# Recurrence step with two halves in three pairs of update banks, delta of one half between the adds of the other, keys and last queries in one stationary, and masks built by ACT

## The edit

Each half now has one set of heads for all batches. The stationary of a retrieval matmul holds 16 columns of keys of this step and 16 of queries of the last step, so one group of four matmuls gives the retrieved values and the answers, and the answer matmuls, their PSUM bank and their copies by ACT are gone. The masked result holds both, in a ring of 16 steps: key rows are the delta of the update, query rows are what is stored. The keys are turned with the queries beside them (two transposes a step for one before), and ACT zeroes the query rows while it copies. The two retrievals of a step share one PSUM bank. The updates have three pairs of banks: the first pieces of both halves share one pair, the second pieces have a pair each. VectorE's order in a step becomes delta 0, add 0.0, delta 1, add 0.1, add 1.0, add 1.1. The masked keys and queries are built by ACT, with 20 operations in 16 steps, one at a time after a tanh of a half, and no longer by VectorE. TensorE retrieves for the next half right after each update. State is kept once and not in two slots.

```diff
-CG = G // NC
-CW = CG * RV
 TCH = 16
 PCH = 32
 PARTS = 3
 BLK = 8
-GRP = 4
+GRP = 2
...
+    TL = 4
+    XW = B // TL * RV
+    PW = 2 * XW
+    PIECES = HH * 2
+    GROUPS = SR // GRP
+    KQ_LD, DV_LD = 16 * 2, 16 * (1 + PARTS * NC)
...
-        sum_parts = sb("rc_sum_parts", [PARTS * PC, PC], BF16)
-        kb, qb = sb("rc_kb", [P, 2, BLK, P]), sb("rc_qb", [P, 2, BLK, P])
-        kt = sb("rc_kt", [P, 2, GRP, P])
-        state = sb("rc_state", [P, 2, NC, CW])
-        faded, arg = sb("rc_faded", [P, NC, CW]), sb("rc_arg", [P, NC, CW])
-        delta = sb("rc_delta", [P, 2, CW])
-        ring = sb("rc_ring", [P, 2, BLK, CW])
+        sum_parts = sb("rc_sum_parts", [PARTS * PC, 2, PC], BF16)
+        kq = sb("rc_kq", [P, SR, HH * TL, 2, J, J])
+        kt = sb("rc_kt", [P, 2, GRP, HH, P])
+        state = sb("rc_state", [P, HH, 2, PW])
+        faded, arg = sb("rc_faded", [P, HH, 2, PW]), sb("rc_arg", [P, HH, 2, PW])
+        delta = sb("rc_delta", [P, 2, BLK, HH, XW])
         ident = sb("rc_ident", [P, P])
         neg_head, one_head = sb("rc_neg_head", [P, J]), sb("rc_one_head", [P, J])
-        own4, neg_own = sb("rc_own4", [P, NC, CG]), sb("rc_neg_own", [P, CG])
+        own8, own, key_rows = sb("rc_own8", [P, TL, 2, J]), sb("rc_own", [P, J]), sb("rc_key_rows", [P, 1])
         ps = ctx.enter_context(nc.psum_tensor("rc_ps", [P, 8, 512], F32))
-        RB, QB, TB = 4, 6, 7
...
+        RB, TB = 6, 7
+        UB = ((0, 2), (0, 4))
...
+                for g in range(G):
+                    x, m = g % B // TL, g % TL
+                    row = 32 * x + 16 + J * m
+                    sp.dma_start(sq_d[J * g:J * g + J, bass.ds(t0, n), :],
+                                 delta[row:row + J, slot, 0:n, g // B, m * RV:(m + 1) * RV]).then_inc(ring_out[slot], 16)
...
+            sp.wait_ge(kq_built, 1)
+            load_kq(0, 2)
...
+                        sp.wait_ge(kq_built, i * 2 + par + 2)
+                        load_kq(1 - par, i * 2 + 3 + par)
...
+                    for h in range(HH):
+                        for p in range(2):
                             pool.wait_ge(state_ready, piece(i, s, h, p))
...
+                            g0 = h * B + p * (B // 2)
+                            pool.tensor_tensor(faded[:, h, p, :].rearrange("p (g v) -> p g v", v=RV),
+                                               state[:, h, p, :].rearrange("p (g v) -> p g v", v=RV),
+                                               bc(dc[:, par, g0:g0 + B // 2, s % TCH].unsqueeze(2), P, B // 2, RV),
                                                ALU.mult).then_inc(faded_ready, 1)
...
+            link(nc.vector.tensor_reduce(out=own[:, :], in_=own8[:, :, :, :].rearrange("p x a m -> p m (x a)"), op=ALU.add, axis=AXX))
+            link(nc.vector.tensor_reduce(out=key_rows[:, :], in_=own[:, :], op=ALU.add, axis=AXX))
+            nc.vector.tensor_scalar(key_rows[:, :], key_rows[:, :], -0.5, 0.5, ALU.mult, ALU.add).then_inc(masks_ready, 1)
+            dve.sem_inc(arg_ready, PIECES)
+            def own_part(i, s, h):
+                slot = s // BLK % 2
+                if s % BLK == 0 and h == 0:
+                    dve.wait_ge(ring_out[slot], (i * (NB // 2) + s // BLK // 2) * (G * 16) + 16)
+                dve.wait_ge(r_ps, turn(i, s, h))
+                nc.vector.tensor_tensor(delta[:, slot, s % BLK, h, :].rearrange("p (g v) -> p g v", v=RV),
+                                        ps[:, RB, 0:XW].rearrange("p (g v) -> p g v", v=RV),
+                                        bc(own[:, :].unsqueeze(2), P, J, RV), ALU.mult).then_inc(delta_ready, 1)
+            def add(i, s, h, p):
+                dve.wait_ge(up_ps, piece(i, s, h, p))
+                dve.wait_ge(faded_ready, piece(i, s, h, p))
+                nc.vector.tensor_tensor(arg[:, h, p, :].rearrange("p (b w) -> p b w", b=2),
+                                        faded[:, h, p, :].rearrange("p (b w) -> p b w", b=2),
+                                        ps[:, UB[h][p]:UB[h][p] + 2, 0:XW], ALU.add).then_inc(arg_ready, 1)
             with dve.Fori(0, T // SR) as i:
                 for s in range(SR):
...
+                    own_part(i, s, 0)
+                    add(i, s, 0, 0)
+                    own_part(i, s, 1)
+                    add(i, s, 0, 1)
+                    add(i, s, 1, 0)
+                    add(i, s, 1, 1)
+            for h in range(HH):
+                own_part(T // SR, 0, h)
...
         def _(act):
+            def place_heads(a, par, j, first, n):
+                src, head = ((kc, neg_head), (qc, one_head))[a]
+                at = (par * TCH + a + first) % SR
+                return act.activation(kq[:, at:at + n, :, a, :, j],
+                                      src[:, par, :, first:first + n].rearrange("p (c m) t -> p t c m", m=J), ACT.Copy,
+                                      scale=head[:, j:j + 1])
+            BUILDS = 5 * J
+            def build(par, n):
+                a, j, first = n // (2 * J), n % J, n // J % 2 * (TCH // 2)
+                if n < 2 * J:
+                    place_heads(0, par, j, first, TCH // 2)
+                elif n < 4 * J:
+                    place_heads(1, par, j, first, TCH // 2 - (1 if first else 0))
+                else:
+                    last = place_heads(1, par, j, TCH - 1, 1)
+                    if n == BUILDS - 1:
+                        last.then_inc(kq_built, 1)
             def copy_turned(slot):
...
+                act.activation(kt[:, slot, :, :, :], ps[:, TB, :].rearrange("p (t a m) -> p t a m", t=GRP, a=HH),
+                               ACT.Copy, scale=key_rows[:, :]).then_inc(kt_copied, 1)
             act.wait_ge(consts_ready, 1)
+            act.wait_ge(masks_ready, 1)
+            act.wait_ge(kq_in[0], KQ_LD)
+            for n in range(BUILDS):
+                build(0, n)
             act.wait_ge(kt_ps, 1)
             copy_turned(0)
             with act.Fori(0, T // SR) as i:
                 for s in range(SR):
...
+                    grp, par = s // GRP, (s // TCH + 1) % 2
+                    if s % TCH == 0:
+                        n = 0
+                    for h in range(HH):
+                        for p in range(2):
+                            act.wait_ge(arg_ready, piece(i, s, h, p) + PIECES)
+                            act.activation(state[:, h, p, :], arg[:, h, p, :], ACT.Tanh).then_inc(state_ready, 1)
+                        if s % GRP == 1 and h == 0:
+                            act.wait_ge(kt_ps, i * GROUPS + grp + 2)
+                            copy_turned((grp + 1) % 2)
+                        elif n < BUILDS:
+                            if n == 0:
+                                act.wait_ge(kq_in[par], i * KQ_LD + (KQ_LD if par == 1 else 2 * KQ_LD))
+                            build(par, n)
+                            n += 1
         @block.tensor
         def _(pe):
...
+            def place_values(s, h):
+                for x in range(TL):
+                    nc.tensor.matmul(ps[32 * x:32 * x + 32, RB, 0:XW].rearrange("p (g v) -> p g v", v=RV), sum_parts[:, x % 2, :],
+                                     bc(vc[:, s // TCH % 2, h * (NC // HH) + x // 2, s % TCH, :].unsqueeze(1), PARTS * PC, J, RV),
+                                     start=True, stop=False, skip_group_check=True)
+            def retrieve(s, h):
+                for x in range(TL):
+                    last = nc.tensor.matmul(ps[32 * x:32 * x + 32, RB, 0:XW],
+                                            kq[:, s % SR, h * TL + x, :, :, :].rearrange("p a m j -> p (a m j)"),
+                                            state[:, h, x // 2, x % 2 * XW:(x % 2 + 1) * XW], start=False, stop=True,
+                                            skip_group_check=True)
+                last.then_inc(r_ps, 1)
+            def update(s, h):
+                for x in range(TL):
+                    last = nc.tensor.matmul(ps[:, UB[h][x // 2] + x % 2, 0:XW], kt[32 * x:32 * x + 32, s // GRP % 2, s % GRP, h, :],
+                                            delta[32 * x:32 * x + 32, s // BLK % 2, s % BLK, h, :], start=True, stop=True,
+                                            skip_group_check=True)
+                    if x % 2 == 1:
+                        last.then_inc(up_ps, 1)
+            def turn_keys(s, t):
+                for h in range(HH):
+                    last = nc.tensor.transpose(ps[:, TB, (t * HH + h) * P:(t * HH + h + 1) * P],
+                                               kq[:, (s + t) % SR, h * TL:(h + 1) * TL, :, :, :].rearrange("p x a m j -> p (x a m j)"),
+                                               ident[:, :])
+                if t == GRP - 1:
+                    last.then_inc(kt_ps, 1)
             pe.wait_ge(consts_ready, 1)
...
+            pe.wait_ge(kq_built, 1)
+            for t in range(GRP):
+                turn_keys(0, t)
+            pe.wait_ge(dv_in[0], DV_LD)
+            place_values(0, 0)
```

(171 more changed lines are left out.)

42 lines of the change are left out of this document (17 added, 25 removed).

## What the kernel has to compute

```python
def step(S, inp):
    k_t, v_t, q_t, d_t = inp
    kn = k_t / (jnp.linalg.norm(k_t, axis=-1, keepdims=True) + EPS_NORM)
    qn = q_t / (jnp.linalg.norm(q_t, axis=-1, keepdims=True) + EPS_NORM)
    retrieved = jnp.einsum('bhnv,bhn->bhv', S, kn)
    delta = v_t - retrieved
    S = jnp.tanh(d_t[..., None, None] * S + kn[..., None] * delta[..., None, :])
    Sq = jnp.einsum('bhnv,bhn->bhv', S, qn)
    out = Sq * (Sq * jax.nn.sigmoid(Sq))
    return (S, out)
```

## Baseline

| quantity | value |
|---|---|
| median of 3 runs | 6782.26 us (6779.93 to 6784.28) |
| the profiled execution, and its span in the trace | 6785.63 us, 6783.9 us |
| PE busy, whole span | 4882.8 us (72%) |
| DVE busy | 4957.0 us (73%) |
| ACT busy | 3397.4 us (50%) |
| POOL busy | 4044.0 us (60%) |
| granted TensorE clock, mean of the span | 0.906 |
| 4000 to 4400 us, within the recurrence: PE, DVE, ACT, POOL busy | 283.94, 293.74, 233.47, 328.18 us of 400, clock 0.99 |

### Profiler output for the unedited kernel

One profiled execution on the slowest core, in us unless ns is written; L12 is line 12 of the kernel. 1 busy time (PEld: TensorE's weight loads), 2 busy tenths in 40 slices (PEclk: granted clock), 3 DMA queues, 4 the chain that ended last, 5 costly groups with the idle time before them and its releaser, 6 DMA issues. The chain is left out here.

```text
span 6783.9 us, 125972 instructions
## 1 busy us (share of the span) xinstructions
PE 4882.8 (72%) x37980; PEld 2475.9 (36%) x37980; DVE 4957.0 (73%) x7563; ACT 3397.4 (50%) x6470; POOL 4044.0 (60%) x3095
## 2 busy tenths in 40 slices
PE   5777777677774989677777777777777774767777
PEld 2333333255552333233333333333333333545554
DVE  7999999788995444377777777777777773348987
ACT  4555555333332566455555555555555553423333
POOL 4555555455552222288888888888888884545554
PEclk8888888888886999899999999999999996778888
DMA  0000000000002232301111111111111113310000
GB/s 13 7 6 6 6 8 6 13 10 12 12 8 73 75 87 81 113 19 27 27 27 27 27 27 27 27 27 27 27 27 27 27 27 72 88 40 13 12 10 9
DMA packets 564044, 204.88 MB, mean 30 GB/s; under 512 B 405848, under 2 KB 533018, under 8 KB 563226
## 3 DMA queue, kind: packets, MB, share of 16 engines
q1 hardware_dynamic: 561122, 193.24, 11.9%
q10 hardware_dynamic: 2304, 4.22, 0.2%
HBM read 109.20 MB, written 91.28 MB: 30 GB/s over the span
## 5 line engine op out<-in xcount | busy, mean ns | idle before, releaser
L1493 POOL TENSOR_TENSOR rc_faded<-rc_state,rc_dc 128x512 f32<-128x512 f32 x2048 | 2242.2, 1116 | 506.6 <-ACT rc_state L1579 500.5
L1552 DVE TENSOR_TENSOR rc_arg<-rc_faded,rc_ps 128x512 f32<-128x512 f32 x2048 | 1312.5, 682 | 695.2 <-PE rc_ps L1642 693.5
L1579 ACT ACTIVATE rc_state<-rc_arg 128x512 f32<-128x512 f32 x2048 | 1256.7, 630 | 1091.4 <-DVE rc_arg L1552 1091.4
L1642 PE MATMUL rc_ps<-rc_delta,rc_kt 32*128 32x256 f32 x8192 | 738.0, 429 | 740.6 <-DVE rc_delta L1533 728.9
L294 POOL TENSOR_TENSOR ss_prod<-ss_state,ss_c_all 128x512 f32<-128x512 f32 x512 | 659.1, 1298 | 541.4 <-ACT ss_c_all L317 290.4
L1642 PEld LDWEIGHTS rc_ps<-rc_delta,rc_kt 32*128 32x128 f32 x8192 | 327.8, 184 | 1200.3 <-DVE rc_arg L1552 1157.4
L682 POOL TENSOR_TENSOR f_pv<-f_s,f_v 128x2048 f32<-128x2048 f32 x128 | 576.4, 4503 | 250.5 <-ACT f_s L721 250.3
L1626 PE MATMUL rc_ps<-rc_state,rc_kb 128*32 128x256 f32 x8192 | 631.0, 384 | 47.9 <-issue 47.9
L947 PE MATMUL f_ps<-f_qk,f_ident 128*128 128x256 f32 x2048 | 568.7, 439 | 97.5 <-DVE f_qk L827 95.0
L1605 PE MATMUL rc_ps<-rc_state,rc_qb 128*32 128x256 f32 x8208 | 626.8, 382 | 1.6 <-ACT rc_ring L1566 1.6
L391 DVE TENSOR_TENSOR_SCAN ss_state<-ss_dA,ss_ps 128x512 f32<-128x512 f32 x512 | 619.2, 1212 | 0.5
(11 more groups left out here) (247 smaller groups left out, 8210.6 us busy)
## 6 DMA issues: line engine op xcount, KB each, us to landing
sq_d<-rc_ring SPq DMA_DIRECT2D x2048, 8.0 KB
rc_vc<-v_d SPq DMA_DIRECT2D x408, 64.0 KB, 2.2
v_d<-pr_parts SPq DMA_DIRECT2D x384, 64.0 KB
po_s<-sq_d SPq DMA_DIRECT2D x128, 128.0 KB, 3.3
rc_kc<-k_d SPq DMA_DIRECT2D x34, 256.0 KB, 2.7
rc_qc<-q_d SPq DMA_DIRECT2D x34, 256.0 KB, 3.1
rc_dc<-d_d SPq DMA_DIRECT2D x34, 256.0 KB, 3.6
f_xt<-x SPq DMA_DIRECT2D x32, 256.0 KB, 2.9
```

Of the source, the lines that this page charges most:

```text
L1493: pool.tensor_tensor(pair(faded, h, p).rearrange("p c (g v) -> p c g v", v=RV), pair(state[:, (s + 1) % 2, :, :], h, p).rearrange("p c (g ...
L1552: nc.vector.tensor_tensor(pair(arg, h, p), pair(faded, h, p), ps[:, 2 * p:2 * p + 2, half(h)], ALU.add).then_inc(arg_ready, 1)
L1579: act.activation(pair(state[:, s % 2, :, :], h, p), pair(arg, h, p), ACT.Tanh).then_inc(state_ready, 1)
L1642: last = nc.tensor.matmul(ps[:, c, half(h)], kt[32 * c:32 * c + 32, grp % 2, s % GRP, :], delta[32 * c:32 * c + 32, s % 2, half(h)], start ...
```

## Forecast, written ahead of the run

The recurrence's chain of engines waiting on each other was taken as the bound: 0.28 us a quiet step plus some 0.23 for builds, 0.51 x 512 = 260 us saved, restarts unchanged, giving 6,525 us, range 6,430 to 6,650.

## Measured

The edit saved 2.5% of the run time.

The changed kernel takes 6,603.5 us (median of 4 runs, 6,595.3 to 6,643.1) against 6,781.1 us before: a ratio of 0.975, 95% interval 0.971 to 0.979, or 178 us less. The profiled execution took 6,596.5 us. Of the four, the one with the highest mean clock (0.863) took 6,595.3 us and the one with the lowest (0.854) 6,643.1 us. In the recurrence, from the first delta to the last, the trace has 2,552.7 us for 512 steps, against 2,735.5 us for 511 before; nearly all of the difference lies there.

The account below looks back on a forecast made before the run.

Parts of the forecast that it names:

- The chain: Recurrence, one step: delta 0, retrieval, delta 1, then the longer of two paths; 4.77 us, 4.7 after small overlaps.
- its last branch: After delta 1: update and adds, 2.15 us, beside second add of half 0, tanh, retrieval, 2.24; the sum uses 2.24.
- The first stretch: Step up to delta 1: delta 0 0.42 us, 0.89 until the retrieval starts, about 0.8 until delta 1; 2.11.
- neither GpSimd nor ACT sets the time: Recurrence: GpSimd needs 4.2 to 4.5 us a step, not the limit; ACT does builds in gaps, off the chain.
- The quiet step: Recurrence step without builds or restarts: 4.98 us before the change, 4.7 us after it.
- a handover of 0.2: From retrieval matmuls (0.61 us) to delta 1: handover estimated at 0.2 us, about 0.8 together.
- A gain of 0.28 us a step: Quiet steps of the recurrence: 0.28 us saved a step by the changed chain, beside some 0.23 for builds.
- The builds: Mask building on VectorE, 1,492 ns an operation: taking it away saves some 0.23 us a step.
- the strongest way to the other side: TensorE, less busy without answers, may lose full clock: a retrieval 1.08 us instead of 0.61; slower 0.09.
- the whole stage at half speed: Recurrence at half clock: four matmul groups a step cost 0.45 us more each, 6.5 us a step, kernel about 7,360.
- 6,525: Whole kernel: predicted time in us, range 6,430 to 6,650, with faster given 0.88.
- The clock term: TensorE's clock loss in the recurrence: priced only as a whole-stage case, about 7,360 us, not in the predicted sum.

## Review

### Why the prediction was right in its direction and in its range, and what was mis-sized

**The main cause.** The change is worth about 360 us by its own mechanism and gives 180 of them back through TensorE's clock. With four matmuls that nobody reads put in after each retrieval of the odd steps, the changed kernel took 6,423.1 us, 358 less than the 6,781.4 of before; without them it takes 6,603.5. The granted clock in 3000 to 5300 us was 0.99 before, 0.87 after the change, and 0.97 with the added matmuls.

**The chain was read rightly up to its last branch.** The prediction held that a step is delta 0, the update, the retrieval of half 1 and delta 1, then the longer of two paths: update and adds of half 1 (2.15 us), or the second add of half 0, tanh, retrieval (2.24 us). It took the second. The first stretch stands in the trace: delta 0 at 3209.30, retrieval at 3210.61, delta 1 at 3211.29, right behind the end of that retrieval. Of the two paths the first ended last. VectorE did the adds of half 1 from 3212.59 on, for 1.29 us, and went from them to delta 0 at 3213.80 without a pause, with the overlap of 0.08 that two operations in a row also had before. The retrieval that this delta reads had ended at 3213.67. It was near: after a retrieval's end delta 1 took 0.07 us to start, and by that measure delta 0 could have started at 3213.74. In all 200 quiet steps that follow another at full clock, delta 0 starts in this way behind the adds. That neither GpSimd nor ACT sets the time holds: tanh is on the path that lost by about 0.06 us.

**Where the quiet step's gain comes from.** Before, each half took 2.49 us from its delta to the next. After, delta 1 starts 1.99 us after delta 0, since it no longer waits for the second add of half 0, and the other half takes 2.51 us, about as before. With VectorE's old order put back in the kernel with the added matmuls, the quiet step went from 4.50 to 4.99 us, in two halves of 2.49 and 2.50, and the kernel from 6,423.1 to 6,718.8 us. So without the order nothing of the gain is left, and taking away the answer matmuls is worth nothing by itself in a quiet step. The order alone isn't shown to be enough. TensorE updates half 1 (from 3211.85) while the second add of half 0 still runs (3211.64 to 3212.32), in a bank of its own; in the kernel before the two shared a bank, and TensorE waited for that add. No run had the new order with the old banks.

**The quiet step was put too long, 4.7 us where it is 4.50.** Two terms carried it. From the start of a retrieval to the delta that reads it the prediction took 0.8 us, with a handover of 0.2 that was a guess; it is 0.68 (3210.61 to 3211.29). From the end of delta 1 to the next delta 0 it took 2.24; it is 2.08 (2.51 from start to start, less 0.43), by the path of the adds. A gain of 0.28 us a step, 143 us, was forecast; it is 0.49, or about 250 us.

**The builds were sized rightly.** The kernel before has 256 steps of 5.44 us where VectorE builds masked keys or queries, 0.45 us over a quiet one, 115 us in all; the prediction took 0.23 us a step, or 118. After the change ACT builds them (0.77 us each in the rows), and steps with a build are 4.50 us at full clock. No run moved the builds alone, but the one with VectorE's old order, in which ACT builds too, has 4.99 us in its quiet steps and none of 5.4. The two terms together are about 365 us, and the run with the clock held up shows 358.

**The clock was weighed as all or nothing, and that step failed.** The prediction named the clock as the strongest way to the other side, but for the whole stage at half speed, at 7,360 us, gave a slower kernel a chance of 0.09, and left the clock out of the sum. (By its own terms, 0.45 us for each of four groups of matmuls on top of 6,525, the whole stage at half speed would be about 7,450.) What happened lies between: 325 of 512 steps ran at full speed at 4.50 us, and the other 187 had half clock for a part; the step that was looked at took 5.74 us. The sum over steps fell by 176 us once the clock was held. The clock term put at nothing and the quiet step put too long worked against each other: of about 360 us of its own the prediction saw 260, and of 180 us given back it saw none. That 6,525 lies as near to 6,603.5 as it does, and in its range, is luck.

**The clock depends on work that nobody waits for.** The answers of the kernel before were off its chain, at 0.60 us for each half of a step, in TensorE's gap. With those cut to one short matmul, the kernel before took 7,119.9 us, 339 more, its clock fell from 0.99 to 0.63, and its mean update matmul went from 429 to 631 ns. In the changed kernel the odd steps have neither answers nor keys to turn. In the stretch of paired steps the clock falls during the update that follows an odd step (0.91 us at 3214.34, where one at full clock takes 0.71). Between 3208.00 and 3214.70, at full clock, TensorE had been busy for 4.38 us of 6.70. The full clock is back by 3218.20; between 3214.80 and 3218.10, at half clock, matmuls followed each other almost without a gap (3.28 us busy of 3.30). The pauses ahead of the fall were only 0.24 to 0.77 us long each. Steps that stay at full clock have the same pauses (0.76, 0.63, 0.24 and 0.68 us from 3366 us on), so a pause of this length doesn't by itself bring the clock down.

The Trainium skill, page "TensorE: Matmul & The Clock Gate", section "What's actually happening", says that the throttled rate is the default and that activity releases the full one; the traces agree, with clocks of 0.87 and 0.97 for the same kernel without and with added work. The same page, section "A second HAM failure mode: psum-queue depth-cycling", tells of a kernel in which small idles between groups of matmuls let the clock swing between half and full; the rows here agree in that the clock swings with no pause over 0.8 us inside the pairs of steps.

**What stays open.** Why the changed kernel runs up to 12 steps of 4.50 us in a row in some stretches and in others falls into pairs of 10.24 us isn't settled by these runs; nor was a cheaper kind of added work tried.

### What to carry to other kernels

Where matmuls off the chain are taken out of a kernel that runs at full TensorE clock in short bursts, price the clock as a part of the sum: find rows of the same matmul at either level, and count on a share of the steps falling to the lower one (here 187 of 512). When the trace of the result shows one matmul with two durations, test it by adding back work that nobody reads; here that made a kernel with more instructions 180 us faster. On an in-order engine shared by two independent halves, put the short operation that releases the other engines ahead of the long one that doesn't, and see that the released engine has a free place to write to: here taking that order back cost the whole gain of a quiet step, 0.49 us. Where two paths of a sum come within 0.1 us of each other, don't name the one that sets the time before a row shows it.

### What the runs showed of the hardware

Unexpected was how sharp the dependence on work is. At quiet steps of 4.5 to 5 us, work of about 0.6 us for each half of a step decides between a mean clock of 0.99 and 0.63 in the kernel before. In the changed kernel the work in every second step decides between 0.87 and 0.97, and that in all steps adds only 0.01 to it. The half clock can also repeat in step with the loop: pairs of steps come at 10.24 us each for 140 us, with the fall at the same place in each.
